# Two fused layers over 8 images: conv rounds of both channel tiles on eight 64x32 places of the array, six shared pixel slots, upsampling in four pieces, no loops

## The chip, the core and the metric

The kernel runs on one core of one Trainium2 chip. The core has five engines that run side by side and meet at semaphores: TensorE (PE, matrix products into PSUM), VectorE (DVE), ScalarE (ACT), GpSimd (POOL) and SyncE (SP, which here issues transfers). 16 DMA engines move data between HBM and SBUF. The metric is the time of one execution in microseconds, the median of several runs.

## The reference

`x` is 8 images of 512 channels of 128x128 pixels, fp32, 268 MB. Two layers follow each other.

```
# layer 0, on sx = x
x   = conv(sx, w_down, stride 2, padding 1, feature_group_count=256)   # (8,256,64,64): pairs of channels, 3x3
labels = kmeans(x[0] normalised per channel, K=8, 10 iterations)       # 256 channels in 8 clusters
v5  = mean of x over the channels of each (sorted) cluster             # (8, 8, 64*64)
mu, var = gmm_fit(v5, N=2, 10 EM iterations)                           # per image
gate = sigmoid(sum(mu ordered by var, w_conv))[label]                  # one number per channel
up  = repeat(gate * x + x, 2, axis=channel) * w_up
x   = bilinear_up_x2(up) + sx
# layer 1
y = relu6(w_guide @ mean(x over pixels)); y = w_fuse @ y
y = relu6((y - bn_mean) / sqrt(bn_var + eps) * bn_gamma + bn_beta)
out = x + y[:, :, None, None]
```

So each image is read once for the convolution and the channel sums, and once more, when its gate and its shift are known, to be added to the upsampled convolution and stored.

## The kernel before

The work is cut into blocks of 16 rows of 256 input channels: 2 MB, 128 partitions with two channels each. An image has 16 blocks: two channel tiles `t` of 8 blocks. The kernel is a pipeline of ten stages of 16 steps. Stage j convolves image j, runs the mixture fit (EM) of image j-1 and finishes image j-2. Stages 0 and 1 finish nothing, stages 8 and 9 convolve nothing, and between stages 0 and 1 stands the k-means on image 0 (`k_means`, on all engines, L639 and L872).

A step of a middle stage does, for one block of each kind:

- Convolution (`conv_taps`, L604): 9 taps times 2 input channels per output channel are 18 matmuls of 128 rows by 64 columns against 512 pixels. Each fp32 matmul is two instructions. The taps are diagonal matrices. The two input channels of a pair lie in the two channel halves, and each half of the array (64 columns) works for its own 64 output channels. ScalarE takes the sum out of PSUM (L573) and sums the input channels (L565). `xin` holds two blocks, `xin[h]` for h = 0, 1; a block is loaded for the step two further on as soon as the convolution and the sums of this one are through (L371 to L376).
- EM (`em_expect`, `em_sums`, `em_update` on VectorE, `block_sums` and `mixture_sums` on TensorE, `em_coefficients` on GpSimd, Ln and Exp on ScalarE): one iteration a step, in 10 of the 16 steps. Before them stand two `start` steps, behind them four `finish` steps with the gates, the channel means and the cluster means of the next image (`next_means`, L705).
- Output: GpSimd stages conv rows (L461, L463) and makes the weights `interp` (L470), TensorE transposes them in pairs of rows (L759, L766), ScalarE copies these into `pairs` (L538, L541) and adds the shift to the block of `x` in `xres` (L560), TensorE multiplies `pairs` with `interp` into four PSUM banks (L816, 9 matmuls a step), and VectorE adds the result to `xres` (L1174, 6 instructions a step). `xres` holds two blocks, each as two channels with transfers and semaphores of their own.

All transfers are issued by SP, in one order (`stage_body` at L365): load of `xin`, store of channel 0 and 1 of `xres` behind `result`, then, behind `stored`, the loads of the same halves of `xres` again. Each engine's program is written out by hand in step order with hardware loops (`Fori`) around it.

## Time and profile before

| | |
|---|---|
| median of 3 runs | 2680.34 us (2669.67 to 2694.41) |
| profiled execution | 2676.03 us, its span 2674.2 us |
| stage 0 (conv of image 0) and k-means | 0 to 305 us |
| stage 1 | 305 to 505 us |
| stages 2 to 7 | 505 to 2238 us |
| stage 8, stage 9 | 2238 to 2458 us, 2458 to 2674 us |
| moved | 538.12 MB read, 268.44 MB written |

The profile's rows give for an engine its busy time, for a group of instructions the line, the operation, the operands and the count, and for a wait who waited for whom. TensorE's ends are modelled. The granted clock of TensorE is 1.00 at 2.4 GHz and 0.50 at 1.2 GHz; means over a stretch lie between.

### The profile page before, as it was taken

The page shows a single profiled execution, that of the slowest core. Times are in us where ns is not written, and L with a number is a line of the kernel's source. Part 1 is how long each engine was busy: PE and PEld are TensorE (multiplying, and loading weights), DVE is VectorE, ACT ScalarE, POOL GpSimd, SP SyncE. Part 2 cuts the span into 40 slices and gives each one's busy share as a digit, 9 for nine tenths or more (in the row PEclk, how much of TensorE's full clock was granted, in tenths as well). Part 3 has the DMA queues.
Part 4 walks back from the last instruction along what each step waited for, and adds up shares of the span by engine and source line. Part 5 has one row for each costly group of instructions (what it writes and reads, how often), then busy time and mean ns, then how long its engine had stood idle before and what let it go on. Part 6 is the DMA issues. An engine that isn't in the chain of part 4 may idle for free.

```text
span 2674.2 us, 36469 instructions
## 1 busy us (share of the span) xinstructions
PE 2223.4 (83%) x10521; PEld 1303.5 (49%) x10521; DVE 1261.2 (47%) x3232; ACT 1312.7 (49%) x1710; POOL 704.4 (26%) x841
## 2 busy tenths in 40 slices
PE   8995789988998889988998899889998897555554
PEld 2365534444564446444654465445644455444443
DVE  0054333266436553466355643565355544766433
ACT  5530144366555654555465555555555554333433
POOL 0000011233223322233232322332232323333332
PEclk9995689999999998999898989998888888677777
DMA  6611044699999999899989999998898787768988
GB/s 251 263 72 61 32 157 180 247 351 355 355 347 351 361 356 364 333 362 363 359 336 354 341 357 370 351 368 317 344 360 335 309 320 283 289 276 302 337 314 303
DMA packets 109814, 808.00 MB, mean 302 GB/s; under 512 B 10880, under 2 KB 10880, under 8 KB 11392
## 3 DMA queue, kind: packets, MB, share of 16 engines
q1 hardware_dynamic: 109696, 806.59, 79.1%
q8 instruction: 54, 0.88, 0.1%
q14 instruction: 64, 0.52, 0.1%
HBM read 538.12 MB, written 268.44 MB: 302 GB/s over the span
## 4 chain that ended last, share of the span: by engine, by line
PE 45%; DMA 19%; issue 16%; DVE 11%; DVEq 4%; SPq 2%; POOL 2%; POOLq 1%; ACT 1%; ACTq 1%
PE ps L623 23%; DMA out<-xres 17%; PE ps L816 12%; DVE xres L1174 5%; PE ps L634 4%; DVEq L1178 2%; PE ps L775 2%; DVE prod L844 1%; DMA xres<-x 1%; DVE odds L857 1%; PE ps L766 1%; POOL interp L470 1%; PE ps L739 1%; POOLq L462 1%; SPq L380 1%
## 5 line engine op out<-in xcount | busy, mean ns | idle before, releaser
L623 PE MATMUL ps<-xin,taps 128*64 128x512 f32 (+1 forms) x4608 | 1151.6, 650 | 11.7 <-DMA xin<-x 11.7
L1174 DVE SCALAR_TENSOR_TENSOR xres<-ps,scale,xres 128x1024 f32<-128x1024 f32 (+2 forms) x768 | 674.9, 924 | 367.1 <-PE ps L816 214.5
L816 PE MATMUL ps<-interp,pairs 128*128 128x256 f32 (+1 forms) x2304 | 579.7, 415 | 167.0 <-DVE xres L1174 106.3
L623 PEld LDWEIGHTS ps<-xin,taps 128*64 128x64 f32 x4608 | 339.5, 142 | 661.3 <-issue 656.5
L470 POOL TENSOR_TENSOR interp<-cst 128x2048 f32<-128x2048 f32 x128 | 462.2, 3611 | 722.1 <-PE ps L816 720.0
L560 ACT ACTIVATE xres<-xres,shift 128x2048 f32<-128x2048 f32 x256 | 502.7, 1995 | 218.4 <-DMA xres<-x 218.4
L816 PEld LDWEIGHTS ps<-interp,pairs 128*128 128x128 f32 x2304 | 483.2, 224 | 249.8 <-issue 167.2
L565 ACT ACTIVATE junk<-xin 128x2048 bf16<-128x2048 f32 x256 | 487.5, 1904 | 26.0 <-issue 18.3
L441 POOL TENSOR_TENSOR coef<-mu,ivar 128x16 f32<-128x16 f32 x80 | 17.7, 221 | 968.7 <-DVEq L862 968.7
L549 ACT ACTIVATE resp<-logp 128x32 f32<-128x32 f32 x160 | 27.9, 221 | 447.3 <-DVEq L1047 447.3
L775 PE MATMUL ps<-resp,feat 128*128 128x16 f32 x640 | 95.0, 282 | 141.8 <-DVEq L1056 141.7
L538 ACT ACTIVATE pairs<-ps 128x128 f32<-128x128 f32 x128 | 35.0, 274 | 320.7 <-PE ps L759 320.6
L775 PEld LDWEIGHTS ps<-resp,feat 128*128 128x128 f32 x640 | 87.6, 212 | 206.7 <-DVEq L1056 204.9
L541 ACT ACTIVATE pairs<-ps 128x512 f32<-128x512 f32 x256 | 139.4, 594 | 17.7 <-PE ps L766 17.0
L573 ACT ACTIVATE conv<-ps 128x512 f32 (+1 forms) x128 | 76.4, 597 | 131.2 <-PE ps L623 110.2
L766 PE MATMUL ps<-cst,stage 128*128 128x128 f32 x1024 | 137.2, 279 | 0.0
L1023 DVE TENSOR_SCALAR varw<-ps 128x2 f32<-128x2 f32 x80 | 12.9, 161 | 242.0 <-PE ps L801 242.0
L634 PEld LDWEIGHTS ps<-mean_w,conv 128*128 128x128 f32 x896 | 111.2, 204 | 29.0 <-issue 29.0
L766 PEld LDWEIGHTS ps<-cst,stage 128*128 128x128 f32 x1024 | 119.5, 144 | 0.0
L634 PE MATMUL ps<-mean_w,conv 128*128 128x8 f32 x896 | 114.3, 267 | 0.0
L428 POOL COPY xin<-xin 128x256 f32<-128x256 f32 x112 | 63.7, 569 | 163.4 <-PE ps L623 149.7
L463 POOL COPY stage<-conv 128x576 f32<-128x576 f32 (+1 forms) x128 | 86.4, 675 | 22.0 <-issue 12.5
(168 smaller groups left out, 1235.4 us busy)
## 6 DMA issues: line engine op xcount, KB each, us to landing
xin<-x SPq DMA_DIRECT2D x128, 2048.0 KB, 10.4
xres<-x SPq DMA_DIRECT2D x256, 1024.0 KB, 6.1
out<-xres SPq DMA_DIRECT2D x256, 1024.0 KB, 10.4
cst<-consts SPq DMA_DIRECT2D x1, 412.0 KB, 3.0
wg<-w_guide SPq DMA_DIRECT2D x1, 256.0 KB, 11.9
wgx<-w_guide_x SPq DMA_DIRECT2D x1, 256.0 KB, 11.1
wf<-w_fuse SPq DMA_DIRECT2D x1, 256.0 KB, 11.0
wd<-w_down SPq DMA_DIRECT2D x1, 18.0 KB, 3.0
```

The source lines that it names most:

```text
L463: pool.tensor_copy(stage[:, 1:, :], conv[:, p, ds(t * PX + CN * (2 * u + h), CN + WC)] .rearrange("c (r w) -> c r w", w=WC)).then_inc(stag ...
L470: pool.tensor_tensor(interp[:, :, :], cst[:, ds(C_COEF + XR * (2 * u + h), XR)].unsqueeze(2).to_broadcast([P, XR, W]), cst[:, C_U:C_U + W] ...
L541: act.activation(pairs[:, 4 * i:4 * i + 4, :].rearrange("c r w -> c (r w)"), ps[:, PS_T + i, :], ACT.Copy).then_inc(tc[1 + i], 1)
L560: act.activation(c, c, ACT.Identity, bias=shift[:, p, 2 * t + i:2 * t + i + 1]) \
L565: act.activation(junk[:, :], xin[:, h, i, 1:, :].rearrange("c r w -> c (r w)"), ACT.Copy, accum_out=xsum[:, p, t, i, ds(2 * u + h, 1)])
L573: act.activation(conv[:, p, ds(t * PX + CN * (2 * u + h), CN)], conv_sum(do_out, h).rearrange("c r w -> c (r w)"), ACT.Copy, accum_out=csu ...
L623: mm = pe.matmul(half[:, :, 1:] if kx == 0 else half, taps[:, 2 * t + i, n, :], tap_input(h, i, ky, kx), start=n == 0, stop=n == len(TAPS) ...
L634: m = pe.matmul(ps[:, bank, c * K:(c + 1) * K], conv[:, p, t * PX + c * P:t * PX + (c + 1) * P], weights[:, t, :], start=t == 0, stop=t == ...
L766: mm = pe.transpose(ps[:, PS_T + i, m * P:(m + 1) * P], stage[:, k:k + 2, :].rearrange("c r w -> c (r w)"), ident)
L775: m = pe.matmul(ps[:, PS_SMALL, SM_BLK:SM_BLK + N * GC] .rearrange("p (n c) -> p n c", n=N), feat[:, GC * q:GC * (q + 1), :].rearrange("p ...
L816: mm = pe.matmul(ps[:, PS_UP + pos // 4, (pos % 4) * W:(pos % 4 + n) * W], pairs[:, m, :], interp[:, pos:pos + n, :].rearrange("c r w -> c ...
L1174: m = dve.scalar_tensor_tensor(dst, up[:, pos * W:(pos + r1 - r0) * W], sc, dst, ALU.mult, ALU.add)
```

## The change

The kernel is written anew around the same ten stages.

- A convolution round does the same 16 rows of both channel tiles: 8 rounds a stage in place of 16 steps. A matmul now takes 64 rows by 32 columns of the array: the pair of halves (`r`) of the input partitions times four groups of 32 output channels are eight places, and tile 1 is loaded with its partition halves exchanged, so that the eight matmuls of one tap use all eight places. Each place writes its own quarter of partitions of bank 0 or 1. The count of matmuls goes from 36 to 72 for the same two blocks, each over the same 512 pixels.
- `xin` and `xres` go, and `slots` comes: six slots of 2 MB. In stages 0 and 1 three pairs of slots hold the input of three rounds. From stage 2 on one pair (slots 0 and 1) holds the round's input, and slots 2 to 5 are a ring for the blocks to be finished, `x` loaded again. A block of the ring is loaded and stored in one transfer of 2 MB.
- SP issues stores and loads of the ring, and the loads of stages 0 and 1. From image 2 on the input of the next round is loaded by ScalarE's queue, behind `conv_out` of this round: one transfer of 128 partitions and two of 64.
- In a stage with output the nine taps stand in the even step alone, cut into 4, 2 and 3. The odd step has none. In stage 1 each step has half of them.
- The upsampling is done in four pieces with one PSUM bank each out of three, and VectorE puts a piece of `update_rows` between the parts of an EM iteration. `interp` is made once for two steps.
- Minimum and maximum of image 0 are taken round by round (`extremes`) and no longer at the start of k-means.
- All loops but two in k-means are written out.

```diff
-U = S // 2
 STEPS = TILES * S
+ROUNDS = B * S
+OUTS = B * STEPS
+SLOTS, RING = 6, 4
+PIECES, UP_BANKS = 4, 3
...
-PS_CONV, PS_T, PS_UP, PS_GRAM, PS_SMALL = 0, 1, 3, 4, 7
+PS_CONV, PS_T, PS_UP, PS_GRAM, PS_SMALL = 0, 2, 4, 4, 7
...
-        xin = sb("xin", [P, 2, 2, XR + 1, W])
-        xres = sb("xres", [P, 2, 2, XR, W])
+        slots = sb("slots", [P, SLOTS, 2, XR + 1, W])
...
+        def load(eng, g):
+            b, s = divmod(g, S)
+            for t, to, from_ in ((0, slice(0, P), slice(0, P)), (1, slice(0, G), slice(G, P)),
+                                 (1, slice(G, P), slice(0, G))):
+                k = slot_of(g, t)
+                eng.dma_start(slots[to, k, :, 1:, :].rearrange("c i r w -> c i (r w)"),
+                              xn[b, t, from_, :, s, :]).then_inc(landed[k], 16)
...
+            for o in range(OUTS):
...
+                sp.wait_ge(result, o + 1)
+                sp.dma_start(ov[b, t, :, :, s, :],
+                             slots[:, k, :, 1:, :].rearrange("c i r w -> c i (r w)")).then_inc(stored[k], 16)
+                if o and o + RING - 1 < OUTS:
+                    sp.wait_ge(stored[ring_slot(o - 1)], 16 * ((o - 1) // RING + 1))
+                    reload(o + RING - 1)
...
+                for n in range(first, end):
...
+                    for t in range(TILES):
+                        acc = ps[:, PS_CONV + t, :].rearrange("c (r w) -> c r w", w=WC)
+                        for i in range(2):
+                            for r in range(2):
+                                part_ = slice(G * r, G * (r + 1))
+                                q = 2 * i + (r if t == 0 else 1 - r)
+                                mm = pe.matmul(acc[Q * q:Q * (q + 1), 1 if top else 0:, 1 if kx == 0 else 0:],
+                                               taps[part_, 2 * t + i, n, :],
+                                               slots[part_, slot_of(g, t), i, lines, cols],
+                                               start=n == 0, stop=n == len(TAPS) - 1)
...
+                    if j < B and h == 0:
+                        if g <= EARLY:
+                            channel_sums(g, range(TILES), True)
+                        else:
+                            channel_sums(g, (1,), True)
+                    if j < B and h == (0 if o >= 0 else 1):
+                        conv_out(g)
+                        if EARLY <= g + 1 < ROUNDS:
+                            load_next(g + 1)
+                    if o >= 0 and o + 1 < OUTS:
+                        shift_rows(o + 1)
+                    if h == 1 and EARLY < g + 1 < ROUNDS:
+                        channel_sums(g + 1, (0,), False)
...
+                    elif out_:
+                        cuts = (0, 4, 6, 9) if h == 0 else (0, 0, 0, 0)
...
+            def extremes(g):
+                dve.wait_ge(conv_done, g + 1)
+                rows = conv[:, 0, 0:TILES * PX].rearrange("c (t s x) -> c t s x", t=TILES, s=S)[:, :, g, :]
+                dve.tensor_reduce(lows[:, :, g], rows, AX.X, ALU.min)
+                dve.tensor_reduce(highs[:, :, g], rows, AX.X, ALU.max)
...
+                    if phase == "iterate":
+                        em_expect(e)
+                        piece(0)
+                        em_responsibilities(e)
+                        piece(1)
+                        em_parts(e)
+                        piece(2)
+                        em_update(e)
+                        piece(3)
```

SP's program in a middle stage, two steps of the kernel before (L352 loads `xin`, L380 stores, L356 loads a half of `xres` again):

```order
L352 ISA [waits halo]
L352 DMA xin<-x 128x2x2048
L379 REGISTER_ALU
L380 ISA [waits result0]
L380 DMA out<-xres 128x2048
L380 ISA [waits result1]
L380 DMA out<-xres 128x2048
L356 ISA [waits stored10]
L356 DMA xres<-x 128x2048
L356 ISA [waits stored11]
L356 DMA xres<-x 128x2048
```

And SP's program of the changed kernel (L356 stores a block of the ring, L342 loads one):

```order
L356 DMA out<-slots 256x1x2048 [waits result]
L342 DMA slots<-x 128x2x2048 [waits stored4]
L356 DMA out<-slots 256x1x2048 [waits result]
L342 DMA slots<-x 128x2x2048 [waits stored5]
```

The load of the convolution's input has left this queue, and a step has two transfers of 2 MB in place of four of 1 MB.

ScalarE's program of an even EM step of the changed kernel (L495 and L498 copy the transposes, L523 is the Ln, L528 the Exp, L465 the channel sums of tile 1, L479 takes the convolution out, L291 is the load of the next round, L510 the shift of the next block):

```order
L523 ACTIVATE logs<-varw 128x18 [waits em_var]
L498 ACTIVATE pairs<-ps 128x128 [waits turned]
L528 ACTIVATE resp<-resp 128x32 [waits em_logp]
L528 ACTIVATE resp<-resp 128x32
L465 ACTIVATE junk,xsum<-slots 128x2048 [waits landed1]
L465 ACTIVATE junk,xsum<-slots 128x2048
L479 ACTIVATE conv,csum<-ps 128x512 [waits staged,conv_ps]
L479 ACTIVATE conv,csum<-ps 128x512
L291 DMA slots<-x 128x2x2048 [waits halo]
L291 DMA slots<-x 64x2x2048 x2
```

Before, ScalarE issued no transfer, and `xin[h]` was loaded by SP while the convolution worked on the other of its two blocks. Now the load waits for the whole round before it, since it goes into the same pair of slots.

TensorE's program of the same even step (L595 are the taps, 8 matmuls each, L738 the last transpose, L753 the upsampling, L762 the block sums, L771 the mixture sums):

```order
L595 MATMUL ps<-slots,taps 32x512 [waits conv_done,landed1,landed0]
L595 MATMUL ps<-slots,taps 32x512 x7
L595 MATMUL ps<-slots,taps 32x8x63 x8
L595 MATMUL ps<-slots,taps 32x512 x16
L738 MATMUL ps<-cst,stage 128x128 [waits turned_out]
...
L762 MATMUL ps<-resp,feat 128x16 [waits em_resp]
L762 MATMUL ps<-resp,feat 128x16 x3
L595 MATMUL ps<-slots,taps 32x8x63 x8
L595 MATMUL ps<-slots,taps 32x512 x8
L753 MATMUL ps<-interp,pairs 128x256 [waits up_taken,turned_out]
L753 MATMUL ps<-interp,pairs 128x256
L771 MATMUL ps<-part,ones 128x34 [waits em_part]
```

Its first row waits for both tiles of the round; everything behind it, the upsampling too, waits with it.

## Rows read from the trace of the kernel before

**Rows 1.** The page, parts 1 and 3: busy time of the engines, DMA queues
```profile
PE 2223.4 (83%) x10521; PEld 1303.5 (49%) x10521; DVE 1261.2 (47%) x3232; ACT 1312.7 (49%) x1710; POOL 704.4 (26%) x841
q1 hardware_dynamic: 109696, 806.59, 79.1%
```

**Rows 2.** Windows: us, busy of PE, PEld, DVE, ACT, POOL, PEclk, DMA share, GB/s
```profile
20.00:140.00 120.00, 120.00 (x535) 45.48 (x532) 0.00 (x0) 69.05 (x89) 5.83 (x15) 1.00 0.66 253
520.00:1700.00 1180.00, 1062.03 (x5226) 600.93 (x5222) 609.61 (x1509) 664.40 (x856) 365.44 (x432) 0.94 0.93 355
505.00:2238.00 1733.00, 1564.68 (x7590) 885.28 (x7590) 883.79 (x2184) 968.60 (x1244) 528.29 (x621) 0.92 0.90 346
2238.00:2458.00 220.00, 125.66 (x566) 105.86 (x566) 150.63 (x365) 84.85 (x110) 80.47 (x89) 0.73 0.76 293
2458.00:2674.00 216.00, 108.32 (x422) 89.16 (x420) 83.43 (x97) 81.13 (x77) 66.00 (x43) 0.74 0.88 320
```

**Rows 3.** Waits of SP's queue: who waited for whom, us, times, longest
```profile
SPq L317 <- DMA out<-xres: 1153.7, 252, 13.6
SPq L380 <- DVEq L1178: 520.5, 162, 12.9
```

**Rows 4.** DMA issues of 20 to 140 us: count, KB each, us to landing
```profile
xin<-x SPq DMA_DIRECT2D x15, 2048.0 KB, 7.2
```

**Rows 5.** DMA issues of 600 to 1000 us
```profile
xin<-x SPq DMA_DIRECT2D x22, 2048.0 KB, 11.8
```

**Rows 6.** Short windows, as rows 2
```profile
2575.00:2577.00 2.00, 2.00 (x7) 1.57 (x7) 0.00 (x0) 0.00 (x0) 0.00 (x0) 0.61 1.02 283
2578.00:2582.00 4.00, 0.54 (x5) 0.30 (x3) 2.34 (x3) 1.98 (x2) 3.76 (x3) 1.00 0.99 418
```

**Rows 7.** The page, part 5: group, count, busy us, mean ns, idle before
```profile
L623 PE MATMUL ps<-xin,taps 128*64 128x512 f32 (+1 forms) x4608 | 1151.6, 650 | 11.7 <-DMA xin<-x 11.7
L816 PE MATMUL ps<-interp,pairs 128*128 128x256 f32 (+1 forms) x2304 | 579.7, 415 | 167.0 <-DVE xres L1174 106.3
```

**Rows 8.** Chain of waits: one step's taps, start us, us, what
```profile
701.52 8.25 PE ps L623 x36
729.60 3.67 PE ps L634 x32
2010.96 5.29 PE ps L623 x12
```

**Rows 9.** Timeline of TensorE in stage 1 and 3: start us, us, instructions
```profile
338.17 0.41 PE L801 MATMUL ps<-part,ones 128*128 128x34 f32 x2
351.25 0.41 PE L801 MATMUL ps<-part,ones 128*128 128x34 f32 x2
871.01 1.06 PE L775 MATMUL ps<-resp,feat 128*128 128x16 f32 x8 [0.75 <-DVEq L1056]
872.01 2.92 PE L623 MATMUL ps<-xin,taps 128*64 128x512 f32 x12
```

**Rows 10.** Timeline of all engines, 338 us: four weight loads begin together
```profile
338.50 0.20 PEld L623 LDWEIGHTS ps<-xin,taps 128*64 128x64 f32 x4
```

**Rows 11.** Timeline of VectorE in an EM step of stage 3
```profile
869.96 0.19 DVE L844 TENSOR_TENSOR esum<-resp 128x32 f32<-128x32 f32 x1 [0.44 <-ACT resp L549]
871.05 0.22 DVE L1057 TENSOR_REDUCE part<-resp 128x2 f32<-128x64 f32 x1 [0.17 <-issue]
877.14 1.28 DVE L1174 SCALAR_TENSOR_TENSOR xres<-ps,scale,xres 128x1024 f32<-128x1024 f32 x1 [0.21 <-PE ps L816]
```

**Rows 12.** Timeline of ScalarE in stage 0
```profile
23.37 1.91 ACT L565 ACTIVATE junk<-xin 128x2048 bf16<-128x2048 f32 x1 [0.26 <-issue]
25.52 1.91 ACT L565 ACTIVATE junk<-xin 128x2048 bf16<-128x2048 f32 x1
30.55 0.60 ACT L573 ACTIVATE conv<-ps 128x512 f32 x1 [3.02 <-PE ps L623]
```

**Rows 13.** Timeline of VectorE where k-means begins
```profile
145.47 8.69 DVE L874 TENSOR_REDUCE lo<-conv 128x2 f32<-128x8192 f32 x1
163.56 1.11 DVE L885 TENSOR_SCALAR xnorm<-conv,lo,hi 128x128 f32<-128x128 f32 x4
```

**Rows 14.** Source line L560: duration ns min/median/max of the shift
```profile
L560 ACT ACTIVATE xres<-xres,shift x256: 1984/1998/2012, 503.8 to 2664.0; 128x2048 f32<-128x2048 f32 x128
```

More of the change, by code:

```diff
@@ L287, in runs @@
-        def runs(em, eng, body):
-            if not em:
-                for t in range(TILES):
-                    with eng.Fori(0, U) as u:
-                        body(t, u, "none", 0)
-                return
-            body(0, 0, "start", 0)
-            with eng.Fori(1, U) as u:
-                body(0, u, "iterate", 2 * u - 2)
-            with eng.Fori(0, 2) as u:
-                body(1, u, "iterate", 2 * u + 2 * (U - 1))
-            for u in range(2, U):
-                body(1, u, "finish", 0)
@@ L414, in _ @@
+            for k in range(RING):
+                sp.wait_ge(stored[2 + k], 16 * OUTS // RING)
         @block.gpsimd
@@ L587, in _, with channel_sums @@
-            stage_body(0, 0, True, False, False)
+            def channel_sums(g, tiles, last):
+                p, s = g // S % 2, g % S
+                for t in tiles:
+                    act.wait_ge(landed[slot_of(g, t)], loads_into(g, t))
+                    for i in range(2):
+                        act.activation(junk[:, :], slots[:, slot_of(g, t), i, 1:, :].rearrange("c r w -> c (r w)"),
+                                       ACT.Copy, accum_out=xsum[:, p, t, i, s:s + 1])
+                        d = act.drain()
+                if last:
+                    d.then_inc(xsummed, 1)
@@ new lines, in shift_rows @@
+            def shift_rows(o):
+                b, q = divmod(o, STEPS)
+                t = q % TILES
+                k = ring_slot(o)
+                if q == 0:
+                    act.wait_ge(params, b + 1)
+                act.wait_ge(landed[k], reloads_into(o))
+                for i in range(2):
+                    c = slots[:, k, i, 1:, :].rearrange("c r w -> c (r w)")
+                    act.activation(c, c, ACT.Identity, bias=shift[:, b % 2, 2 * t + i:2 * t + i + 1]) \
+                        .then_inc(shifted, 1)
@@ L657, in k_means @@
                 ROUNDS = CHUNKS // 2
-                for h in range(2):
-                    conv_taps(1, 0, 0, h, "start", False)
+                conv_taps(S, 0, len(TAPS))
                 turn(0, 0, first=True)
@@ L782, in step @@
[L782 to L790 removed]
+                    taps_of(cuts[0], cuts[1])
@@ L1187, in _ @@
+            for g in range(S):
+                extremes(g)
+            dve.drain()
             dve.wait_ge(pads_ready, 1)
```

818 lines of the change are left out of this document (384 added, 434 removed).

## The prediction

> **What bounds the kernel now.** I read the queues and the busy times first, then windows by stage, then SP's waits, and last the chain of waits and single steps. All data go through one queue [rows 1], 806 MB. In stages 2 to 7 the DMA engines are busy 90% of the time at 346 GB/s, and 93% at 355 GB/s over most of it [rows 2]; full, that is 355/0.93 = 382 GB/s. TensorE is busy 90% in the same 1733 us. So both are near their end there, and an EM step of stage 3 shows why: taps 8.25, upsampling, transposes and sums of one step fill TensorE [rows 8, 9]. SP's longest waits are for stores to land before their half block can be loaded again [rows 3]: the transfers are held by buffers. In stage 0 TensorE sets the pace (busy 120 of 120 us, DMA 0.66), and stages 8 and 9 have DMA shares of 0.76 and 0.88 with TensorE half idle [rows 2].
>
> The sum is made against the profiled 2676 us (span 2674 us); the median of the runs, 2680 us, stands 0.2% above it, less than the runs differ.
>
> **The taps.** Before, 36 instructions take 8.25 us [rows 8]: two places work side by side, so a beat of two instructions takes 0.459 us, and two blocks take 16.5 us. With eight places a beat holds eight instructions, and a round of 144 instructions is 18 beats, 8.3 us. It must not take longer to issue them: four weight loads with the products between them begin within 0.20 us less the 0.14 that the last runs [rows 10], some 20 ns a pair, and eight pairs in 0.459 us leave 57 ns for each. The far bound is 115 ns a pair, from weight loads of 128 columns (32 in 3.67 us [rows 8]); then a round would take 16.6 us and nothing would be won. The row of the conv itself is the nearer one. So TensorE loses 8.2 us a round of 1151.6/64 = 18 us [rows 7].
>
> **Stage 0 and k-means.** A round now needs 4.19 MB at 418 GB/s (pure streaming, [rows 6]), 10.0 us, and on ScalarE four sums 2.15 apart and two copies of about 0.75, 10.1 us [rows 12]. The first round's input lands at about 14 us (2.3 of latency, see below, and 10 of streaming behind the tables), so eight rounds end at 14 + 81 = 95 us. The two reductions of 8.69 us [rows 13] shrink to two of a last slice, 2 x 1.1. TensorE then does the first round of stage 1 in front of k-means, 8.3 us, to 105 us. Before, the same point stood at 163.6 us [rows 13]: **-58 us**. If ScalarE or the loads lag it is -45.
>
> **Stage 1.** An EM step takes 351.25 - 338.17 = 13.1 us [rows 9], with three taps between block sums and mixture sums. Two remain there, and the rest of the chain stays: about 11.6. Ten steps give 15 us, and the four finish steps lose half of 8.25 each but keep their 3.67 us of means and their chains, 10 us: **-25 us**, between 0 and -45.
>
> **Stages 2 to 7, the step that decides.** The input of a round has one pair of slots. So a round of two steps takes at least C + L: C from the landing to the issue of the next load, and L to its landing. For C in an EM round: 4 taps 3.7, transpose and first piece 1.0, VectorE's piece 1.35 (half of what 1.28 us per 1024 columns gives for two channels) and 1.15 to the responsibilities (869.96 to 871.05), block sums 1.06, 2 taps 1.8, a piece 0.85, mixture sum 0.4, 3 taps 2.8 [rows 8, 9, 11]; the sum is 14.1. Two copies out and the issue add 2.1: C = 16.2 us. In other rounds VectorE's part and the sums fall away: 13.1.
>
> L: a 2 MB load with nothing beside it lands in 7.2 us [rows 4], of which 2.10 MB at 418 GB/s are 5.0, so 2.2 are latency. Two of them alone take 2.2 + 10.0 = 12.2. But the last piece of the even step ends at the same time, and SP then issues a store and a load, again 4.19 MB. The trace has only one queue, so how two share is not shown; if all 8.39 MB are served together at 382 GB/s, L = 2.2 + 22.0 = 24.2. The nearest row is a load of 2 MB in the crowded queue, 11.8 us [rows 5], so 24 for two, and I take 24.2. Then the round is 40.4 us with EM and 37.3 without, a stage 5 x 40.4 + 3 x 37.3 = 314 us, six of them 1884 against 1733 [rows 2]: **+151 us**. The engines would be idle 7 of 40 us, when the ring of four is landed and the load not yet issued. What hid this before was that the load of one block ran beside the convolution of the other. The odd step (copies 1.5, shift 4.0 [rows 14], pieces 5.4, an EM iteration) takes about 17 us from the end of the even one and fits under L; it is what is late next, at 16.6 + 17 = 33.6 us a round.
>
> The Trainium skill, "DMA: Bandwidth & Descriptors", section on queues, rings and completion order, says that each DMA engine takes turns between the queues that it has work for. No run here shows it yet; by that rule the upper value of L holds, and the sum is the one above.
>
> **Stages 8 and 9.** Without loads of input, the ring of four lets a step go at the pace of 4.19 MB at 320/0.88 = 364 GB/s, 11.5 us, or of VectorE's 12 to 13 in EM steps. Before they take 220/16 = 13.8 and 216/16 = 13.5 us [rows 2]. I take 204 and 191 us: **-16 and -25 us**, between -10 and -60 together. Written-out loops, the larger pieces and the two halved `interp` builds cost nothing: GpSimd waits most of the time, and registers and branches are not on the chain.
>
> **Sum.** 2676 - 58 - 25 + 151 - 16 - 25 = **2703 us**, 1.0% above before, the forecast. A measurement of this kernel can tell about 1% from no change.
>
> **The rivals.**
> 1. *The transfers fill up, because the load of the input goes ahead of the ring.* If L is nearer 12.2 than 24.2, the odd step's end at 33.6 us decides, near the 12.6 MB/382 = 33 us of the transfers. Six stages are 6 x 8 x 34 = 1632 us, -101, and the total 2676 - 101 - 124 = 2451 us. For it: SP's transfers are needed only two steps later, and streaming without changes of direction runs at 418 [rows 6]. Against: nothing puts one queue ahead. It decides from L below 17 us. In between, L = 20 gives 36 us a round and about 2510.
> 2. *Slower by a worse C or L.* Where stores and loads meet, the rate falls to 283 GB/s [rows 6]. In the new rounds SP's store and ScalarE's load meet for 4.19 MB: 14.8 against 11.0 us, +3.8 a round, +182 in all. Or TensorE has cooled down while it waits: the granted clock is 0.73 where it is half idle [rows 2], six beats take 5.29 in place of 2.92 us [rows 8, 9], so four taps cost 3.3 more, +158. One of them gives about 2870 us, both 3040.
> 3. *The eight places do not work side by side.* If the two row halves take turns, a round of taps is 16.6 us, the rounds 8.3 us longer, +398, and stage 0 stays at TensorE's pace: about 3150 us. The trace shows two column halves at once and no row halves. The Trainium skill, "TensorEngine Tiling (Array Packing)", section "Restrictions and Gotchas", says that different row tiles cannot use the same PSUM bank at once; here both halves write bank 0, in different quarters. By that rule this rival would be the outcome, and no row of this trace shows it either way.
>
> **How the numbers follow.** Forecast case (C + L as above, 2600 to 2800) 0.40: 0.09 of it faster by over 1%, 0.14 within, 0.17 slower. Rival 1 0.36, rival 2 0.18, rival 3 0.06. Faster 0.45, same 0.14, slower 0.41. The range leaves out rival 3, the upper half of rival 2 and little below rival 1: 2430 to 2880 us. The forecast case alone is 2600 to 2800.
>
> **What would show it.** Taps: 144 instructions in about 8.3 us in stage 0 and the start of k-means near 105 us. Stages 2 to 7: the even step's taps begin right when `landed1` comes, and every 40 us; ScalarE's three transfers take some 24 us from issue to landing, and the DMA rate is near 12.6/40 = 315 GB/s. If rival 1 is right, the taps do not wait, and the rate is above 360. If rival 2 is, the first four taps take 7 us, or the landing over 26. Rival 3 shows as two products at a time in stage 0. The prediction is wrong if the landing is well under 20 us with SP's queue full, or if C is far from 16 us.

## The result, and the profile after

The changed kernel takes **2833.16 us** (median of 10 runs, 2810.41 to 2861.13), the kernel before 2688.73 us beside it. The ratio is **1.058**, with an interval of 1.051 to 1.064: slower by 5.8%. Executions of one kernel fall into a faster and a slower state, and the ratio is that of the fast ones (the medians alone give 1.054). The forecast was 2703 us, +1.0%. The profiled execution took 2817.63 us, its span is 2815.8 us.

The stages, from the issues of each image's last store and of the first input load by ScalarE (the parts after add up to 2815.8 us):

| us | before | after | forecast of the difference | difference |
|---|---|---|---|---|
| stages 0, 1 and k-means | 505 | 501 | -83 | -4 |
| of it up to the first mixture update | 314 | 337 | -58 | +23 |
| stages 2 to 7 | 1733 | 1932 | +151 | +199 |
| stage 8 | 221 | 215 | -16 | -6 |
| stage 9 | 215 | 168 | -25 | -47 |

The page of the changed kernel, parts 1, 3, 5 and 6 (answers to [rows 1], [rows 7] and [rows 4, 5]):

```profile
PE 1943.3 (69%) x15129; PEld 1250.6 (44%) x15129; DVE 1417.2 (50%) x3760; ACT 1297.1 (46%) x1710; POOL 461.5 (16%) x703
...
q1 hardware_dynamic: 79744, 605.10, 58.3%
q10 hardware_dynamic: 26880, 201.34, 21.7%
...
L595 PE MATMUL ps<-slots,taps 64*32 64x512 f32 (+1 forms) x9216 | 712.9, 751 | 361.2 <-issue 261.4
...
slots<-x ACTq DMA_DIRECT2D x48, 2048.0 KB, 9.6
slots<-x ACTq DMA_DIRECT2D x96, 1024.0 KB, 16.5
slots<-x SPq DMA_DIRECT2D x32, 1024.0 KB, 32.3
```

The taps are down from 1151.6 to 712.9 us of TensorE, and TensorE is now busy 69% in place of 83%, so the engine was relieved as the change says. What grew is waiting. The two last rows are the transfers of 64 partitions. ScalarE's two of 1 MB stand in its queue behind the whole one of 2 MB, so their 16.5 us to landing hold its 9.6. Counted from the first issue of a round, the whole one lands after 9.6 us, the first half after 15.1 and the second after 22.8 (medians): 1 MB takes another 5.5 and then 7.6 us, while the ring's transfers run beside all three.

Windows of the changed kernel, columns as in [rows 2]: two stretches of stage 0, stages 2 to 7, four short ones of one round, stage 8, and most of stage 9:

```profile
30.00:38.00 8.00, 3.03 (x64) 0.87 (x48) 2.35 (x2) 4.68 (x7) 0.00 (x0) 0.96 1.03 211
90.00:172.00 82.00, 44.57 (x576) 14.28 (x576) 9.35 (x9) 37.08 (x49) 1.84 (x3) 0.75 1.01 220
505.00:2433.00 1928.00, 1383.31 (x11056) 872.02 (x11056) 1007.58 (x2568) 958.34 (x1246) 341.96 (x520) 0.77 0.84 309
860.00:866.00 6.00, 3.90 (x27) 3.43 (x25) 5.69 (x17) 5.80 (x6) 1.15 (x5) 1.00 1.01 410
868.00:872.00 4.00, 0.00 (x0) 0.00 (x0) 3.53 (x8) 0.00 (x0) 2.61 (x3) 0.50 1.03 229
874.90:881.30 6.40, 6.35 (x65) 1.79 (x66) 0.00 (x0) 0.00 (x0) 0.00 (x0) 0.57 1.01 425
875.00:885.00 10.00, 8.39 (x74) 3.25 (x74) 2.12 (x6) 3.31 (x6) 0.00 (x0) 0.73 1.02 425
2433.00:2648.00 215.00, 142.56 (x575) 116.27 (x574) 169.66 (x430) 82.13 (x109) 53.86 (x81) 0.73 0.79 308
2700.00:2780.00 80.00, 48.90 (x216) 40.28 (x216) 45.54 (x80) 42.17 (x42) 21.33 (x20) 0.85 1.01 427
```

Read the last two columns together. In stage 0 and at 868 us the DMA engines are busy all the time (1.01 to 1.03) and move 211 to 229 GB/s; seven us later, and in stage 9, the same share moves 425. A share of 1.0 thus says nothing about bytes. The slow stretches lie where transfers of 64 partitions are under way. In them every packet is slow, those of SP's whole transfers too: of 868 to 872 us each queue moved 0.46 MB, and a packet of 8 KB took about 0.59 us in both, against 0.31 else. But not every stretch with a half under way is slow. This round's first half landed at 867.2 us, its second at 874.9, and from 860 to 866 us, with a whole store of SP beside the first half, the rate is 410 GB/s. Why the first half runs at the full rate beside a whole transfer, and the last one mostly does not, was not tested.

One round with EM, ScalarE's issues of the input load, then TensorE (start us, us, instructions):

```profile
850.68 2.06 ACTq L291 DMA_DIRECT2D slots<-x  x3
893.57 1.67 ACTq L291 DMA_DIRECT2D slots<-x  x3
```

```profile
862.86 1.04 PE L735 MATMUL ps<-cst,stage 128*128 128x128 f32 x8
874.95 6.38 PE L595 MATMUL ps<-slots,taps 64*32 64x512 f32 x64 [11.06 <-issue]
881.26 0.33 PE L738 MATMUL ps<-cst,stage 128*128 128x128 f32 x1
881.43 1.89 PE L753 MATMUL ps<-interp,pairs 128*128 128x256 f32 x8
884.92 1.06 PE L762 MATMUL ps<-resp,feat 128*128 128x16 f32 x8 [1.61 <-DVEq L1043]
885.92 2.07 PE L595 MATMUL ps<-slots,taps 64*32 64x504 f32 x32
887.92 1.13 PE L753 MATMUL ps<-interp,pairs 128*128 128x256 f32 x4
889.12 3.00 PE L595 MATMUL ps<-slots,taps 64*32 64x512 f32 x48
```

The load is issued at 850.68, the taps begin at 874.95 (L = 24.3 us), the next load is issued at 893.57 (C = 18.6 us). TensorE has stood 11 us for the landing. The first four taps take 6.38 us, 1.6 us each, mostly at the clock's lower level (0.50 while TensorE stood, 0.57 over the four); the other five take 5.07, 1.0 each. From here on L is counted from the issue of the load to the first tap, and C from there to the next issue, as means over the 47 rounds from the second of stage 2 on, worked out from all rounds of a trace. For the changed kernel they are 22.7 and 17.5 us, and 48 x 40.2 = 1930 us are stages 2 to 7.

### The profile page after: what moved, and what is told of

The parts are those of the page before. It is cut to its first block, busy times and chain, and to the rows that moved or that the text cites. A ratio compares the mean times of both kernels' runs of the same rounds, so it can differ in the third digit from the quotient of the medians.

```text
span 2815.8 us, 41295 instructions
## 1 busy us (share of the span) xinstructions
PE 1943.3 (69%) x15129; PEld 1250.6 (44%) x15129; DVE 1417.2 (50%) x3760; ACT 1297.1 (46%) x1710; POOL 461.5 (16%) x703
## 4 chain that ended last, share of the span: by engine, by line
PE 44%; issue 23%; DMA 11%; DVE 8%; ACT 7%; DVEq 3%; ACTq 3%; SPq 0%; POOL 0%; POOLq 0%
PE ps L595 20%; PE ps L753 13%; DMA slots<-x 9%; ACT slots L510 4%; DVE slots L1136 3%; PE ps L762 3%; ACTq L291 3%; PE ps L609 2%; PE ps L735 2%; ACT conv L479 2%; DVEq L835 2%; DMA out<-slots 2%; PE ps L738 1%; ACT pairs L495 1%; DVE odds L851 1%
## 5 line engine op out<-in xcount | busy, mean ns | idle before, releaser
L1136 DVE SCALAR_TENSOR_TENSOR slots<-ps,scale,slots 128x512 f32<-128x512 f32 (+2 forms) x1280 | 746.4, 638 | 720.9 <-PE ps L753 707.8
L595 PE MATMUL ps<-slots,taps 64*32 64x512 f32 (+1 forms) x9216 | 712.9, 751 | 361.2 <-issue 261.4
L753 PE MATMUL ps<-interp,pairs 128*128 128x256 f32 (+1 forms) x2304 | 712.8, 465 | 29.1 <-POOL interp L416 24.8
L753 PEld LDWEIGHTS ps<-interp,pairs 128*128 128x128 f32 x2304 | 528.5, 254 | 197.1 <-issue 95.2
L510 ACT ACTIVATE slots<-slots,shift 128x2048 f32<-128x2048 f32 x256 | 497.7, 1992 | 192.6 <-DMA slots<-x 101.0
L595 PEld LDWEIGHTS ps<-slots,taps 64*32 64x32 f32 x9216 | 190.4, 125 | 725.5 <-issue 722.3
L465 ACT ACTIVATE junk<-slots 128x2048 bf16<-128x2048 f32 x256 | 487.8, 1906 | 51.1 <-DMA slots<-x 40.6
L416 POOL TENSOR_TENSOR interp<-cst 128x2048 f32<-128x2048 f32 x64 | 230.9, 3608 | 476.1 <-PE ps L753 469.9
L498 ACT ACTIVATE pairs<-ps 128x128 f32<-128x128 f32 x128 | 35.4, 277 | 479.1 <-PE ps L738 478.0
L479 ACT ACTIVATE conv<-ps 128x512 f32<-128x512 f32 x128 | 75.2, 593 | 378.7 <-PE ps L595 378.5
L738 PE MATMUL ps<-cst,stage 128*128 128x128 f32 x128 | 49.3, 385 | 284.7 <-ACT pairs L495 284.4
L762 PE MATMUL ps<-resp,feat 128*128 128x16 f32 x640 | 117.0, 319 | 138.7 <-DVEq L1043 138.7
L495 ACT ACTIVATE pairs<-ps 128x512 f32<-128x512 f32 x256 | 141.1, 587 | 125.5 <-PE ps L735 122.8
L762 PEld LDWEIGHTS ps<-resp,feat 128*128 128x128 f32 x640 | 108.7, 256 | 188.7 <-DVEq L1043 188.7
L738 PEld LDWEIGHTS ps<-cst,stage 128*128 128x128 f32 x128 | 20.0, 156 | 348.3 <-ACT pairs L495 303.6
L735 PE MATMUL ps<-cst,stage 128*128 128x128 f32 x1024 | 170.3, 323 | 0.0
L834 DVE TENSOR_TENSOR prod<-feat,cdiff 128x512 f32<-128x512 f32 x80 | 156.9, 1962 | 21.7 <-POOLq L394 12.1
## 6 DMA issues: line engine op xcount, KB each, us to landing
slots<-x SPq DMA_DIRECT2D x144, 2048.0 KB, 17.3
out<-slots SPq DMA_DIRECT2D x128, 2048.0 KB, 13.2
slots<-x ACTq DMA_DIRECT2D x96, 1024.0 KB, 16.5
```

The lines of the kernel that those rows point to most:

```text
L416: pool.tensor_tensor(interp[:, :, :], cst[:, C_COEF + XR * s:C_COEF + XR * (s + 1)].unsqueeze(2).to_broadcast([P, XR, W]), cst[:, C_U:C_U ...
L465: act.activation(junk[:, :], slots[:, slot_of(g, t), i, 1:, :].rearrange("c r w -> c (r w)"), ACT.Copy, accum_out=xsum[:, p, t, i, s:s + 1])
L479: act.activation(conv[:, p, at:at + CN], ps[:, PS_CONV + t, :], ACT.Copy, accum_out=csum[:, p, t, s:s + 1])
L495: act.activation(pairs[:, 4 * part:4 * part + 4, :].rearrange("c r w -> c (r w)"), ps[:, PS_T + part, :], ACT.Copy).then_inc(turned_out, 1)
L510: act.activation(c, c, ACT.Identity, bias=shift[:, b % 2, 2 * t + i:2 * t + i + 1]) \
L595: mm = pe.matmul(acc[Q * q:Q * (q + 1), 1 if top else 0:, 1 if kx == 0 else 0:], taps[part_, 2 * t + i, n, :], slots[part_, slot_of(g, t), ...
```

## Experiments

Theory H: transfers of 64 partitions move half as many bytes in the same time as whole ones. Theory S: a round of stages 2 to 7 is C + L in series.

### Whole transfers, all halves

```diff
-            for t, to, from_ in ((0, slice(0, P), slice(0, P)), (1, slice(0, G), slice(G, P)),
-                                 (1, slice(G, P), slice(0, G))):
+            for t, to, from_ in ((0, slice(0, P), slice(0, P)), (1, slice(0, P), slice(0, P))):
```

> Tile 1 of the input is loaded in one transfer of 128 partitions like tile 0; the exchange of its partition halves is left out, so its channels are not in their places. Nothing else changes. Theory H (transfers of 64 partitions run at half the rate: about 210 GB/s in stage 0 against 420 with whole ones): stage 0 falls from 20 us a round to the 10.5 us of ScalarE and of the taps, -76 us; in stages 2 to 7 the load of a round lands some 5 us sooner (2.1 MB at 420 in place of 210 GB/s), 48 rounds, -240 us. Total about 2500 us. Rival R (the half transfers are innocent, the rate of stage 0 comes from something else in the new loads, for example three rounds in flight in one queue): within 1% of the changed kernel, 2800 to 2850 us, and stage 0 stays at 20 us a round.

Measured (e1_whole): 2587.16 us, 0.961 of the kernel before (0.950 to 0.971), so 9% below the changed kernel. The window of stage 0 and that of stages 2 to 7:

```profile
22.00:100.00 78.00, 65.39 (x1104) 26.25 (x1080) 16.43 (x14) 65.64 (x87) 4.32 (x7) 0.98 1.02 418
505.00:2233.00 1728.00, 1325.96 (x10702) 850.06 (x10702) 982.96 (x2505) 922.06 (x1195) 336.96 (x508) 0.79 0.84 338
```

The same share now moves 418 GB/s, a round of stage 0 takes 10.0 us, and stage 2 begins at 420 in place of 501 us: -81, where theory H said -76. Stages 2 to 7 take 1793 us, -140 and not -240: L fell by 2.6 us, not by 5. The packets of a round show why (medians over the same 47 rounds). From issue to last byte the changed kernel moves 4.19 MB of input and 2.8 MB of the ring in 21.9 us, with whole transfers the same in 19.1; less 1.0 us to the first packet, that is 336 and 387 GB/s. The halves are under way for 13 us of it, but the rate is low only for some of that time, 866 to 873 us in the round shown, and the loss is 3 us. Rival R falls.

```diff
-            for t, to, from_ in ((0, slice(0, P), slice(0, P)), (1, slice(0, G), slice(G, P)),
-                                 (1, slice(G, P), slice(0, G))):
+            for t, to, from_ in ((0, slice(0, G), slice(0, G)), (0, slice(G, P), slice(G, P)),
+                                 (1, slice(0, G), slice(G, P)), (1, slice(G, P), slice(0, G))):
```

> Tile 0 of the input is now loaded in two transfers of 64 partitions as well, which doubles the suspected cost. Theory H: in stages 2 to 7 another 2.1 MB at 210 in place of 420 GB/s, +3 to +5 us a round, so +150 to +240 us; in stage 0, which already moves 220 GB/s, little: 0 to +10 us. Total 2970 to 3070 us. Rival R (halves innocent): 2800 to 2850 us.

Measured (e2_all_halves): 3024.04 us, 1.126 of before (1.114 to 1.138). Stages 2 to 7 take 2123 us, +191, L is 26.2 us; stage 2 begins 10 us later. A window of stage 0:

```profile
30.00:100.00 70.00, 35.83 (x528) 11.96 (x512) 8.29 (x8) 30.31 (x41) 1.84 (x3) 0.78 1.02 217
```

Halving tile 0 too costs stage 0 almost nothing, since the whole transfers behind the halves in one queue had run at 220 GB/s already. With this H is shown from both sides. The trace agrees with the Trainium skill, "SBUF — State Buffer", section "Door 1: The DMA port swizzle", which says that partitions 0 to 63 reach only 8 of the 16 ports and 64 to 127 the other 8: halves alone move 217 GB/s here, whole transfers 418. I had not weighed that rule in the prediction. The 410 GB/s with a whole store beside a half are no case of it.

### The exchange on the side of HBM

```diff
-        xn = x.rearrange("b (t i c) (s r) w -> b t c i s (r w)", t=TILES, i=2, r=XR)
+        xn = x.rearrange("b (h t i c) (s r) w -> b t h c i s (r w)", h=2, t=TILES, i=2, r=XR)
...
+            for t in range(TILES):
+                k = slot_of(g, t)
+                for i in range(2):
+                    eng.dma_start(slots[:, k, i, 1:, :].rearrange("c r w -> c (r w)"),
+                                  xn[b, t, :, :, i, s, :]).then_inc(landed[k], 16)
...
-                                q = 2 * i + (r if t == 0 else 1 - r)
+                                acc = ps[:, PS_CONV + r, :].rearrange("c (r w) -> c r w", w=WC)
+                                q = 2 * t + i
```

> The channels of the input are laid out so that the eight places are used without an exchange: row half r holds tile r, and the two slots hold the channel quarters 0, 1 and 2, 3 of both tiles. Each slot is loaded in two transfers of 128 partitions and 1 MB (one for each input of a pair). Row half r writes bank r instead of both writing both banks. Theory H: as with whole transfers of tile 1, so stage 0 at about 10.5 us a round and the total at 2500 us, 7% below the kernel before. If 1 MB transfers by ScalarE's queue cost more than 2 MB ones, some 1 us a round more, 2550 us. Rival R: 2800 to 2850 us.

Measured (e3_mapped): 7492.01 us, 2.79 times the kernel before: a miss by a factor of three. ScalarE's issue of the last two of a round's four loads, and a window in which only they run:

```profile
2981.28 48.66 ACTq L291 DMA_DIRECT2D slots<-x  x2
```

```profile
3012.00:3032.00 20.00, 0.00 (x0) 0.00 (x0) 0.00 (x0) 2.01 (x2) 0.00 (x0) 0.50 0.13 53
```

The packets are as quick as ever (0.31 us for 8 KB), but the DMA share is 0.13, two engines of 16, and 53 GB/s. The source of these transfers is 2 x 64 rows of 8 KB, so its outermost dimension has two entries. The window fits the Trainium skill, "DMA: Bandwidth & Descriptors", section "Rules for kernel authors": an outermost dimension below 16 confines a transfer to at most so many engines. The issue of these two takes 48.66 us, and ScalarE's work stands behind it. So this run says nothing on the eight places or on 1 MB transfers.

### The exchange on TensorE

```diff
+            for t in range(TILES):
+                eng.dma_start(slots[:, k, :, 1:, :].rearrange("c i r w -> c i (r w)"),
+                              xn[b, t, :, :, s, :]).then_inc(landed[k], 16)
...
-                                q = 2 * i + (r if t == 0 else 1 - r)
+                                q = (2 * i + r + t) % 4
...
+        rolled = cst[:, C_ID + Q:C_ID + Q + P]
...
+                    return pe.matmul(to, rows_, rolled, start=True, stop=True)
```

> Tile 1 is loaded whole and unexchanged, and its eight products per tap use the other places by writing quarter (2i + r + 1) mod 4. So the convolution of tile 1 lies one quarter further on in the partitions; the tables that meet it there are rolled by a quarter, and the transpose puts the channels back in order (a product with the identity's columns rolled by 32 in place of the identity). One product and one copy an image bring the scale back. Theory H: the time of the kernel with the exchange left out, 2587 us (2570 to 2610), 4% below the kernel before. Rival: the product with the rolled identity is dearer than the transpose, which takes 0.33 us for two instructions; doubled it would add 9 x 64 x 0.15 = 90 us or less, 2680 us.

Measured (e6_order): **2585.6 us**, 0.952 of the kernel before (0.949 to 0.954). It computes all that the changed kernel does and takes as long as the one that left the exchange out (2587.16), so the product with the rolled identity costs nothing that can be measured beside the transpose. It is 4.8% faster than the kernel before.

### TensorE's clock

```diff
+                    if g >= EARLY:
+                        for _ in range(12):
+                            pe.matmul(ps[:, PS_CONV, :], ident, cst[:, 0:PX // CR], start=True, stop=True)
```

> From stage 2 on TensorE does 12 products of the identity that nobody needs (512 columns each, 5.5 us at the upper clock level, 10 at the lower one) in front of its wait for the load of the round. Theory W (TensorE is at the lower clock level when the load lands, which costs 6.4 us in place of 3.7 for the first four taps, on the path from the landing to the next load): -2.5 us a round, -120 us, about 2710 us. Rival (the clock does not come back by then, or the products run past the landing): 0 to +100 us, 2830 to 2930 us.

> The changed kernel with 8 products that nobody needs ahead of the wait for the load, in place of the 12 that ran past the landing (C fell to 16.1 us with EM and 13.3 without, but the taps began 28 us after the load's issue). Theory W (the lower clock level costs 2.7 us of C): the 8 products take 7 us and end before the landing, L stays at 22.7, C is 16 to 17 with EM, so a round is 2 to 2.5 us shorter: about 2720 us. Rival (they run past it again, or the clock is gone by the landing): 2800 to 2900 us.

Measured: 2959.74 us with 12 products (e4_warm, 1.100 of before, 1.088 to 1.112), 2818.17 us with 8 (e12_warm8, 1.045 by the medians, 2698.0 beside it). A round of the first, TensorE:

```profile
907.63 10.47 PE L580 MATMUL ps<-cst 128*128 128x512 f32 x24
918.80 3.88 PE L598 MATMUL ps<-slots,taps 64*32 64x512 f32 x64 [0.70 <-DMA slots<-x]
...
927.26 3.31 PE L598 MATMUL ps<-slots,taps 64*32 64x504 f32 x32
```

Where TensorE worked until shortly before the taps, the first four take 3.88 us in place of 6.38. In rounds with EM, C is 16.5 us on average in place of 19.1, in the others 13.2 in place of 14.4; near the 16.2 and 13.1 of the prediction. So the lower clock level costs 2.6 us of C in a round with EM. The gain is not to be had this way: 12 products at that level run past the landing, L is 27.9; with 8 L is 24.8, and C + L is 40.4 against 40.2. Theory W holds for C, and the rival for the time.

### The ring left out

```diff
-                sp.dma_start(slots[:, k, :, 1:, :].rearrange("c i r w -> c i (r w)"),
-                             xv[b, t, :, :, s, :]).then_inc(landed[k], 16)
+                sp.dma_start(slots[:, k, :, 1:2, :].rearrange("c i r w -> c i (r w)"),
+                             xv[b, t, :, :, s, 0:W]).then_inc(landed[k], 16)
```

(and the same for the store)

> The changed kernel with the transfers of the ring cut to one row of 16: the loads of blocks to be finished and the stores move 1/16 of their bytes, so the output is left out but for that. Theory Q (the load of the input shares the DMA engines with the ring's store and load, packet by packet): alone it takes 2.2 us of latency, 2.1 MB at 420 and 2.1 MB at 210 GB/s, L = 17 us in place of 22.7; with C = 17.5 us a round of 34.7 us, -265 us in stages 2 to 7, and stages 8 and 9 at the pace of VectorE. Total 2520 to 2580 us. Rival (L is a price of ScalarE's queue or of the halves alone): L stays above 21 us.

Measured (e9_no_ring): 2597.11 us (one run). From issue to last byte the load takes 17.0 us in place of 21.9, so the ring costs the input 4.9 us, and theory Q holds for L; up to the first tap it is 18.4. But C is 18.0, and stages 2 to 7 take 1755 us, 36.6 a round with almost no ring. In a round with EM the load was issued at 909.29 and landed at 927.06:

```profile
925.79 1.91 PE L735 MATMUL ps<-cst,stage 128*128 128x128 f32 x8
927.63 3.93 PE L595 MATMUL ps<-slots,taps 64*32 64x512 f32 x64
937.04 1.06 PE L762 MATMUL ps<-resp,feat 128*128 128x16 f32 x8 [3.26 <-DVEq L1043]
```

```profile
928.76 3.52 DVE L834 TENSOR_TENSOR prod<-feat,cdiff 128x512 f32<-128x512 f32 x1
```

TensorE leaves the odd step's work at about 927.6, 0.6 us after the landing, so a still earlier load would hardly have moved the taps: the odd step takes 18.4 us from the issue. And C grows although the clock is up (four taps 3.93 us). VectorE's product `prod` now falls beside GpSimd's `interp`, takes 3.52 us (more on this below), and the block sums begin 5.6 us behind the fourth tap, in the changed kernel 3.6. C is 20.2 us in rounds with EM, and the round 38.6. So this chain lies right behind the loads.

### Shorter C

```diff
-                        cuts = (0, 4, 6, 9) if h == 0 else (0, 0, 0, 0)
+                        cuts = (0, 0, 9, 9) if h == 0 else (0, 0, 0, 0)
...
+                    if o >= 0 and h == 0:
+                        shift_rows(o + 1)
```

> As the kernel before it in this call, and in an even step of a stage with output the last transpose, the first two pieces and the block sums come ahead of all nine taps, which stand together behind them; ScalarE shifts the next block ahead of the sums of tile 1. Theory S (a round is C + L in series: C from the first tap to the next load, 18.8 us with EM and 14.5 without, L 20.1 us with whole transfers): C becomes 8.3 us of taps, two copies and the issue, 10 to 11 us; C + L is then 31 us and the chain of two output steps with an EM iteration, about 34 us a round, takes over: 37.3 less 34 over 48 rounds, -160 us, about 2430 us. Rival (L grows as C shrinks, because the 12.6 MB of a round at 340 to 380 GB/s are the bound anyway): 37 us a round, 2560 to 2600 us.

> The changed kernel, half transfers and all, with that order alone. Theory S: C 17.5 to about 11 us, L stays 22.7 us or a little above, a round of about 34.5 us in place of 40.2, -270 us: 2560 us. Rival (L grows as C shrinks): above 2750 us.

Measured: 2615.85 us on top of the rolled order (e7_late, 0.963, 0.959 to 0.967), 2736.08 us alone (e8_late_only, 1.007, 1.005 to 1.010). Alone it takes 89 us off stages 2 to 7 (1843), a third of what was expected; on the rolled order it loses 1%. C came down to 11.5 and 12.1 us, and L rose to 26.1 and 26.2. It is not the load that got slower: it lands 17.3 and 20.0 us after its issue, and the taps begin 9 and 6 us later, so the reason that the first rival gave, the bytes of a round, does not hold. All nine taps of a round, here at the upper clock level:

```profile
1026.27 8.13 PE L598 MATMUL ps<-slots,taps 64*32 64x512 f32 x144
```

A round of taps does take 8.1 us, as the prediction had it. But TensorE works in order, so while they run no product of the EM iteration gets through, and with halves and without, most rounds with EM take 38 to 41 us. Theory S was too simple: the two output steps and the taps form a second chain that is nearly as long as C + L.

### The taps spread, and ScalarE's order

```diff
-                        cuts = (0, 4, 6, 9) if h == 0 else (0, 0, 0, 0)
+                        cuts = (0, 0, 3, 9) if h == 0 else (0, 0, 0, 0)
...
+                    ahead = out_ and cuts[2] < cuts[3]
+                    if ahead:
+                        up_piece(o, 3)
```

> The kernel with whole transfers and the rolled order (2586 us), and in an even step of a stage with output: last transpose, two pieces, block sums, three taps, third piece, mixture sums, fourth piece, six taps; ScalarE shifts the next block ahead of the sums of tile 1. Theory T (with all nine taps ahead of the rest or in one place the round is bound by TensorE's and VectorE's chain, since an EM iteration waits while the taps run; measured there 40.5 us a round with EM): the last six taps, 5.5 us, run beside VectorE's update and the start of the next iteration, so the chain falls to some 36 us, C is 13 us, L 20 to 22, a round 35 to 36 us with EM and 33 without; against 38.9 and 33 now that is -3 us on 30 rounds of EM, -90 to -120 us: 2470 to 2500 us. Rival (the whole is bound by C + L still, with C no shorter because the pieces stand between the taps): 2560 to 2620 us.

Then VectorE's order in the odd step:

```diff
-                        piece(2)
-                        em_update(e)
+                        if h == 0:
+                            piece(2)
+                        em_update(e)
+                        if h == 1:
+                            piece(2)
```

> As the kernel before it in this call, and in an odd EM step VectorE updates the mixture ahead of its third piece, so that two pieces (3.1 us, one input in PSUM) lie beside GpSimd's 3.6 us for interp. Theory P (VectorE's product of two inputs in SBUF, prod, waits while GpSimd makes interp: 3.5 us in the 35 steps where the two meet, 0.7 to 1.0 in the others): prod takes 1.0 to 1.5 us in most even EM steps, 2 us off the chain in 30 rounds, -40 to -60 us against the kernel before it. Rival (that chain is not what a round waits for): no difference within 10 us, with the shorter prod all the same.

Measured: 2612.78 us (e10_spread) and 2613.93 us (e11_spread_dve), 0.968 and 0.969 by the medians, no gain over the rolled order alone. C is 13 us, L 24.5. Timeline of e10_spread, the end of an odd step and the even one behind it:

```profile
912.01 3.61 POOL L417 TENSOR_TENSOR interp<-cst 128x2048 f32<-128x2048 f32 x1 [0.18 <-issue]
912.65 3.51 DVE L846 TENSOR_TENSOR prod<-feat,cdiff 128x512 f32<-128x512 f32 x1
914.14 1.91 ACT L466 ACTIVATE junk<-slots 128x2048 bf16<-128x2048 f32 x1 [6.98 <-DMA slots<-x]
...
918.35 1.09 ACT L496 ACTIVATE pairs<-ps 128x512 f32<-128x512 f32 x2
919.00 0.47 PE L736 MATMUL ps<-cst,stage 128*128 128x128 f32 x1 [9.00 <-ACT pairs L496]
```

ScalarE waits 7 us for the landing of tile 0 to sum it, and the copies of the transposes, ready since 910, stand behind; TensorE waits 9 us for these copies. The step meant to run beside the load again waits for the load. `prod`, a product of two tiles in SBUF, takes 3.51 us where GpSimd makes `interp`, and ends 0.5 us behind it. Over a whole kernel, durations in ns (min/median/max), of the changed kernel and then of the one before:

```profile
L834 DVE TENSOR_TENSOR prod<-feat,cdiff x80: 691/978/3802, 339.5 to 2591.9; 128x512 f32<-128x512 f32 x80
```

```profile
L844 DVE TENSOR_TENSOR prod<-feat,cdiff x80: 691/812/1062, 316.2 to 2394.0; 128x512 f32<-128x512 f32 x80
```

In the changed kernel 35 of the 80 overlap `interp`, with a median of 3.51 us, the others 0.69; before, none did. The pieces, which have one input in PSUM, take 0.74 us beside it and without it. With VectorE's new order the mean of `prod` fell from 1.95 to 1.49 us, and the time did not move: this run decides for the rival.

```diff
-                        if g <= EARLY:
-                            channel_sums(g, range(TILES), True)
-                        else:
-                            channel_sums(g, (1,), True)
+                        channel_sums(g, range(TILES), True)
...
-                    if h == 1 and EARLY < g + 1 < ROUNDS:
-                        channel_sums(g + 1, (0,), False)
```

> As e11_spread_dve, and ScalarE no longer sums tile 0 of the next round at the end of the odd step: both tiles are summed in the even step, behind the shift and ahead of taking the convolution out. In e10_spread and e11_spread_dve ScalarE stood at that place 7 us for the landing of tile 0, with the copies of the even step's transposes behind it, and TensorE stood 9 us for these copies. Theory A (that wait of ScalarE gave back what the shorter C had won): the even step's transposes are copied 7 us earlier, the pieces and the block sums are through when the load lands 20 us after its issue, the taps begin at 21 us in place of 25, and a round with EM takes 34 to 35 us in place of 38.5: -4 us on 30 rounds, -120 us, 2490 us (2470 to 2530). Rival (GpSimd's interp and VectorE's wait for it, or the 12.6 MB a round at 340 to 360 GB/s, 35 to 37 us, are next behind it at once): 2570 to 2610 us.

Measured (e13_sums): **2574.53 us**, 0.947 of the kernel before (0.942 to 0.951). The wait is gone, but of 120 us only 39 came. The same place there:

```profile
902.17 2.08 PE L731 MATMUL ps<-cst,stage 128*128 128x128 f32 x9
903.46 3.61 POOL L417 TENSOR_TENSOR interp<-cst 128x2048 f32<-128x2048 f32 x1 [0.18 <-issue]
905.41 2.20 DVE L841 TENSOR_TENSOR prod<-feat,cdiff 128x512 f32<-128x512 f32 x1
907.12 3.52 PE L757 MATMUL ps<-interp,pairs 128*128 128x256 f32 x8 [2.87 <-POOL interp L417]
912.73 1.07 PE L766 MATMUL ps<-resp,feat 128*128 128x16 f32 x8 [2.09 <-DVEq L1050]
913.73 4.46 PE L593 MATMUL ps<-slots,taps 64*32 64x512 f32 x48
```

The load of this round was issued at 889.1 and landed at 910.2, when TensorE was in the pieces that had waited for `interp`; the block sums and then the taps follow. From the issue to these transposes are 13.1 us, from them to the taps 11.5, and from the taps to the next issue 13.8: 38.4 us. That is the chain next in line; e9_no_ring had met its like at 38.6 in rounds with EM. Against the rolled order alone (0.952) the gain is within the intervals. What the same order would give with `interp` made in time was not tried.

## Why the prediction was right and wrong

Direction: the forecast case, C + L in series, is what happened, but it was put at +1%. Its signs came: the taps begin at the landing in every round with EM, the rounds are 40.2 us apart (40 foretold), and the rate is 309 GB/s (315 foretold). The chance of slower was 0.41, and 2833 us lies inside 2430 to 2880. That it does is in part luck: the upper end was room for half of rival 2, and most of the excess came from stage 0, for which no rival stood and whose worst case was -45 us.

1. **The taps**: right. 144 instructions in 8.13 us at the upper level (8.3 foretold), eight places side by side. Rival 3 falls, and so, for this pattern, does the rule of the Trainium skill, "TensorEngine Tiling (Array Packing)", section "Restrictions and Gotchas": both row halves wrote the same banks at once, since 144 instructions in 8.13 us leave no room for turns (16.6 us). The busy time of L595 is 712.9 and not 64 x 8.3 = 531 us, because many of the taps ran at the lower clock level (3824 instructions in bursts with a granted clock below 0.75 took 94 ns each, the others 66).
2. **Stage 0, -58 us**: wrong, and the dearest step. The mis-sized term is "4.19 MB at 418 GB/s, 10.0 us". [Rows 6] measured transfers of 128 partitions, and half of the new bytes go by 64. A round took 17 to 21 us, and k-means began its transposes at 190 and not 105 us. With whole transfers the step came out nearly as foretold (10.0 us a round, the eighth of the stage and the first of stage 1 through at 109 us). The miss is 81 us.
3. **Stage 1, -25 us**: right, from 337 to 501 us after and 314 to 505 before, -27.
4. **Stages 2 to 7, +151 us**: the mechanism is right, the size +199. C was 17.5 in place of 15.0 on average (16.2 and 13.1 by 5 and 3), +117 us over 48 rounds. About 100 of these are the lower clock level, a term that the forecast put at nothing and rival 2 at 3.3 us for four taps; e4_warm measured it at 2.6 us of C with EM and 1.2 without. L was 22.7 in place of 24.2, -71. But that L came near is luck, two errors against each other: 7.0 and not 8.4 MB move in it, and at 336 and not 382 GB/s because of the halves.
5. **Stages 8 and 9, -16 and -25 us**: -6 and -47. In stage 9 nothing but the ring is left, and it runs at 427 GB/s with a share of 1.01, where I took 364. Stage 8 takes 13.4 us a step with the DMA share at 0.79, where I took 12.75.
6. **Rival 1** (2451 us, 0.36) was judged too likely. Nothing put the load ahead of the ring: L was 22.7, and the queues shared about equally. And its 34 us a round rested on "16.6 + 17 us". In e9_no_ring the odd step took 18.4 and C 20.2 us with EM, 38.6, because the expectation waits for `prod` beside `interp`, which C did not hold. No run had L below 17 us in the rounds with EM, but the least that any reached is 36.6 us a round, so as far as e9_no_ring shows a shorter L alone would not have given 2451 with this order of steps. "The two halved `interp` builds cost nothing" was true only under the cover of the landing.
7. **Rival 2**: of its two parts the clock came, and the mixing of stores and loads did not. In stage 9 loads and stores of the ring move 427 GB/s, and in e13_sums all three together move 403 from an issue to about the landing (889.1 to 909 us). The 283 GB/s of [rows 6] were a window of 2 us.

The miss of 115 us (+142 against +27, profiled executions) is 81 from step 2, -2 from step 3, 48 from step 4, 10 from stage 8 and -22 from stage 9.

## What to carry to other kernels

Before a transfer is split by partitions, ask which rate the trace has for that shape: a rate measured on 128 partitions does not hold for 64, and a full DMA share hides the difference, so read the share and the GB/s together. An exchange of channels that a matrix product needs may be had free where a product passes over the data anyway, here in the transpose. Where one buffer is shared between load and use, the round is the longer of C + L and the chain of all the rest, and an in-order engine that waits for the landing (ScalarE for a sum, TensorE for the taps) ties the rest to the load again.

## What the runs showed of the hardware

- Transfers of 64 partitions with little or nothing beside them ran at 217 to 225 GB/s (e2_all_halves in stage 0, e9_no_ring from 880 to 887 us), whole ones at 418 to 427. Whole transfers in the same queue as halves (stage 0 of the changed kernel, 211 to 220) or in another (868 to 872 us, 229) were slowed with them, but not always: from 860 to 866 us a half and a whole store moved 410.
- Transfers whose source has an outermost dimension of 2 ran on 2 of 16 DMA engines, 53 GB/s, and the issue of two of them held ScalarE's queue for 48.66 us.
- Two queues with work got about equal shares: in the changed kernel the input's moved 1.16 MB and the ring's 1.28 MB from 860 to 866 us, and 0.46 MB each from 868 to 872 us. This fits queues that take turns.
- VectorE's product of two SBUF tiles took 3.51 us beside GpSimd's `interp` and 0.69 without it, and its work with one operand in PSUM took 0.74 us either way. The trace agrees with the Trainium skill, "SBUF — State Buffer", section "SBUF: two separate sides": the pair of ports that VectorE and GpSimd share is held for a whole instruction, and a VectorE instruction with two inputs in SBUF needs it.
- After standing 11 us for a load TensorE took 1.6 us a tap for the first four (granted clock 0.57), against 1.0 where it had worked until shortly before them.
